# Four-layer graph stack on 4096 nodes: first row tiles loaded one by one, six tiles of a later pass moved between two blocks

### What does this kernel compute?

```python
h = relu(layernorm(x));  x = x + A_rownorm @ h @ W_in + A.T_rownorm @ h @ W_out   # both read pass 0
h = relu(layernorm(x));  x = x + (A.T @ h) * inv_colsum                           # pass 1
h = relu(layernorm(x));  x = x + concat([h, A @ h]) @ W2                          # pass 2
h = relu(layernorm(x))
x1 = silu((A @ h) @ W3 + b)                                                       # pass 3
x  = x + silu((A @ x1) @ W3 + b)                                                  # pass 4
```

### Which lines change?

It has three parts. At the start, the first four row tiles are loaded by four transfers of 0.5 MB in place of two of 1 MB, behind x group 0 and ahead of x group 1; the product with row tile 0 stands ahead of the first transposes; 22 matmuls of the identity with itself stand ahead of that; the normalise steps of x groups 1 and 2 move into the first four tiles ("first quarters") of slab 0. In the list of visits, tiles 0 to 5 of visit 7 (pass 3, chunk 0, block 0) move between block 2 and block 3 of visit 4, the products get other PSUM tensors (SUMS, with psQ for visit 5), and where a tile opens the sum of the next pass, its product for the own pass comes first. The steps of the normalise chain stand later in the programs.

```diff
+    WARM = 22
+        AHEAD = 6
+        moved = [tile for tile in TILES if tile[0] == 7 and tile[1] < AHEAD]
+        TILES = [tile for tile in TILES if tile not in moved]
+        ahead = TILES.index((4, 3 * TS))
+        TILES[ahead:ahead] = moved
+        FIRST = [min(n for n, tile in enumerate(TILES) if tile[0] == v) for v in range(len(VISITS))]
+        END = [max(n for n, tile in enumerate(TILES) if tile[0] == v) + 1 for v in range(len(VISITS))]
+        SUMS = [1, 0, 1, 0, 1, 2, 1, 0, 1, 0, 1, 0]
...
-        LAST1 = dict(AFTER1, add=(11, 12), stats=(13, 14), aggregate=(15, 16), norm=(20, 21), split=(21, 22))
+        LAST1 = dict(AFTER1, add=(11, 12), stats=(13, 14), aggregate=(15, 16), norm=(21, 23), split=(22, 25))
...
-                      norm=(17, 19), split=(18, 20))
+                      norm=(19, 21), split=(20, 22))
...
-        SOONER = dict(STEPS2, rows=(1, 2), add=(3, 4), stats=(4, 6), aggregate=(5, 8), norm=(8, 11),
-                      split=(9, 12))
+        SOONER = dict(STEPS2, rows=(2, 3), add=(4, 5), stats=(6, 7), aggregate=(7, 9), norm=(11, 13),
+                      split=(12, 14))
...
-            return psT if v % 2 == 0 else psP
+            return (psP, psT, psQ)[SUMS[v]]
...
+            def load_first(r):
+                sp.dma_start(raw[:, r // 2, r % 2, :], adj_t[:, r, 0:WIDE]
+                             ).then_inc(head_in[r // 2] if r % 2 == 0 else raw_in[r // 2], 16)
...
+            for r in range(4):
+                load_first(r)
             sp.dma_start(x[:, BANK:WIDE].rearrange("p (t d) -> p t d", d=P), x_t[:, GT:TS, :]).then_inc(x_loaded[1], 16)
-            load_super(0, 0, guard=False)
             sp.dma_start(x[:, WIDE:2 * WIDE].rearrange("p (t d) -> p t d", d=P), x_t[:, TS:2 * TS, :]).then_inc(x_loaded[2], 16)
+            load_super(0, 1, guard=False)
...
             def slab(J, first=False, last=False):
                 natural_lo(J, 0)
                 if first:
-                    split_h(1, pt[:, BANK:2 * BANK], LN0 + 1, True)
+                    split_h(0, pt[:, 0:BANK], LN0, True)
+                    natural_lo(J, 1)
+                    for step in (0, 1):
+                        first_step(1, step)
...
+                    if first and q == 0:
+                        first_step(1, 3)
+                    if first and q == 1:
+                        split_h(1, pt[:, BANK:2 * BANK], LN0 + 1, True)
+                    if first and I == 0 and u >= 1:
+                        first_step(2, (0, 1, 3)[u - 1])
...
-            for g, step in ((0, 0), (0, 1), (1, 0), (1, 1), (0, 3), (1, 3)):
-                first_step(g, step)
-            split_h(0, pt[:, 0:BANK], LN0, True)
+            for step in (0, 1, 3):
+                first_step(0, step)
...
+                        if first and q == 0:
+                            transposes(0, 0)
...
-            transposes(0, 0)
+            for n in range(WARM):
+
+                pe.matmul(psE[:, 0, 0:P], ident[:, :], ident[:, :], start=True, stop=True)
             slab(0, first=True)
...
+                    if k // TS in both and not opens:
+                        next_pass()
...
+                    end = tile_product(k, place2(n), first, last, None if v == 5 else chunks_done(sum_before(v)),
+                                       product_of(v), w_hi, w_lo)
+                    if k // TS in both and opens:
+                        end = next_pass()
+                    end.then_inc(a_used, 1)
```

More of the change, by code:

```diff
@@ L115, in gnn_stack_kernel @@
         raw_in = [sem(f"raw_in{s}") for s in range(NRAW)]
+        head_in = [sem(f"head_in{s}") for s in range(2)]
         keep_in = sem("keep_in")
@@ L256, in gnn_stack_kernel @@
         TILES = [(v, J * TS + j) for v, visit in enumerate(VISITS) for J in visit[2] for j in range(TS)]
-        END = [sum(TS * len(visit[2]) for visit in VISITS[:v + 1]) for v in range(len(VISITS))]
+        AHEAD = 6
[6 more added lines that the diff above has]
+        SUMS = [1, 0, 1, 0, 1, 2, 1, 0, 1, 0, 1, 0]
         LAST2 = 3
@@ L326, in product_of, with sum_before @@
         def product_of(v):
-            return psT if v % 2 == 0 else psP
+            return (psP, psT, psQ)[SUMS[v]]
+        def sum_before(v):
+            return max((w for w in range(v) if SUMS[w] == SUMS[v]), default=v - 2)
         def chunk_sum(oc):
@@ L380, in slab @@
                     if I + 1 < SUP:
-                        load_super(J, I + 1, guard=not (first and I == 0))
+                        if not (first and I == 0):
+                            load_super(J, I + 1, guard=True)
                     elif not last:
@@ L558, in natural_hi @@
                 g = J * SLOTS + q
-                if q % 2 == 0:
+                if first and q in (0, 2):
+                    act.wait_ge(head_in[q // 2], 16)
+                elif q % 2 == 0 or first and q < 4:
                     act.wait_ge(*nat_landed(J, q))
@@ L569, in slab @@
                 if first:
-                    split_h(1, pt[:, BANK:2 * BANK], LN0 + 1, ACT.Relu)
+                    split_h(0, pt[:, 0:BANK], LN0, ACT.Relu)
+                    natural_hi(J, 1, first)
                 if not first:
@@ L581, in slab @@
                     u = q % 4
-                    if q + 1 < SLOTS:
+                    if q + 1 < SLOTS and not (first and q == 0):
                         natural_hi(J, q + 1, first)
@@ L605, in slab @@
                         split_group(1, q // 4 - 3)
-                    if first and q % 4 == 1 and 1 <= q // 4 <= NG - 2:
+                    if first and q % 4 == 1 and q // 4 <= NG - 2:
                         n = q // 4 + 1
                         split_h(n, pt[:, n % 2 * BANK:(n % 2 + 1) * BANK], LN0 + n, ACT.Relu)
-            split_h(0, pt[:, 0:BANK], LN0, ACT.Relu)
             slab(0, first=True)
@@ L863, in slab @@
                         add_q(J, I - 1, first)
-                    if first and I + 2 < NG:
+                    if first and q == 0:
[4 more added lines that the diff above has]
+                        first_step(2, (0, 1, 3)[u - 1])
+                    elif first and 0 < I and I + 2 < NG:
                         first_step(I + 2, u)
@@ L1165, in transposes @@
                     pe.wait_ge(*nat_landed(J, q + 2))
+                    if J == 0 and q == 0:
+                        for h in range(2):
+                            pe.wait_ge(head_in[h], 16)
                 for b in range(2):
@@ L1285, in _ @@
                     p, c, Js, both = VISITS[v]
-                    first, last = n == END[v] - TS * len(Js), n == END[v] - 1
+                    first, last = n == FIRST[v], n == END[v] - 1
                     if k % GT == 0:
@@ L1290, in _, with next_pass @@
                     pe.wait_ge(a_lo, base(2) + n + 1)
-                    if k // TS in both:
+                    opens = len(both) > 0 and n == END[v] - TS * len(both)
+                    def next_pass():
                         if k % GT == 0:
                             pe.wait_ge(hs_lo, split_count(p + 1, k))
-                        opens = n == END[v] - TS * len(both)
                         if opens and v == BOTH[0]:
@@ L1301, in _ @@
                             pe.wait_ge(part_out, 2 * BOTH.index(v))
+                        if opens and v == 6:
+                            pe.wait_ge(p_out, 2 * chunks_done(5))
                         u_hi, u_lo = (g_hi, g_lo) if p == 2 else (h_hi, h_lo)
-                        both_banks(psQ, place2(n), u_hi[:, k * P:(k + 1) * P], u_lo[:, k * P:(k + 1) * P], opens, last)
+                        return both_banks(psQ, place2(n), u_hi[:, k * P:(k + 1) * P], u_lo[:, k * P:(k + 1) * P],
+                                          opens, last)
+                    if k // TS in both and not opens:
+                        next_pass()
                     w_hi, w_lo = (g_hi, g_lo) if p == 3 else (h_hi, h_lo)
-                    tile_product(k, place2(n), first, last, chunks_done(v - 2),
-                                 product_of(v), w_hi, w_lo).then_inc(a_used, 1)
+                    if first and v == 5:
+                        pe.wait_ge(part_out, 2 * (BOTH.index(3) + 1))
+                    end = tile_product(k, place2(n), first, last, None if v == 5 else chunks_done(sum_before(v)),
[3 more added lines that the diff above has]
+                    end.then_inc(a_used, 1)
                 if n < T:
```

### Where does the old version spend its time?

One profiled execution on the slowest core, in us unless ns is written; L12 is line 12 of the kernel. 1 busy time (PEld: TensorE's weight loads), 2 busy tenths in 40 slices (PEclk: granted clock), 3 DMA queues, 4 the chain that ended last, 5 costly groups with the idle time before them and its releaser, 6 DMA issues.

```text
span 1261.6 us, 16312 instructions
## 1 busy us (share of the span) xinstructions
PE 1226.7 (97%) x6080; PEld 1022.0 (81%) x6080; DVE 977.8 (78%) x1262; ACT 891.6 (71%) x1474; POOL 124.6 (10%) x164
## 2 busy tenths in 40 slices
PE   5999999999999999999999999999998999999998
PEld 4888888888888887878887777888887888888886
DVE  6998777787777888998998978565647946449887
ACT  5777777777777888788887787565546735448774
POOL 1000000000000223203213211010101000000000
PEclk9999999999999999999999999999999999999999
DMA  8877777878878978999999989675756867658794
GB/s 284 296 293 290 282 269 277 290 267 296 302 285 292 342 290 295 324 343 333 334 331 327 335 309 334 243 290 201 250 185 234 320 229 297 251 215 318 277 390 167
DMA packets 116655, 362.17 MB, mean 287 GB/s; under 512 B 5728, under 2 KB 12640, under 8 KB 116576
## 3 DMA queue, kind: packets, MB, share of 16 engines
q1 hardware_dynamic: 112352, 359.03, 78.6%
q10 hardware_dynamic: 4224, 2.10, 0.6%
HBM read 291.90 MB, written 69.21 MB: 286 GB/s over the span
## 4 chain that ended last, share of the span: by engine, by line
PE 83%; DVE 8%; ACT 3%; POOL 2%; issue 1%; DMA 1%; SPq 0%; ACTq 0%; POOLq 0%; DVEq 0%
PE psP L1126 20%; PE psT L1126 11%; PE psP L1128 10%; PE psT L1172 8%; PE psQ L1126 6%; PE psT L1128 5%; PE psQ L1100 4%; PE psQ L1102 4%; PE psQ L1101 4%; PE psQ L1128 3%; PE psE L1137 2%; DVE lo L1012 2%; DVE lo L1041 2%; DVE stats L764 1%; DVE lo L888 1%
## 5 line engine op out<-in xcount | busy, mean ns | idle before, releaser
L1041 DVE TENSOR_TENSOR lo<-raw,hi 128x1024 fp32r<-128x1024 f32 x231 | 277.9, 1227 | 119.2 <-ACT hi L703 118.6
L703 ACT ACTIVATE hi<-raw 128x1024 fp32r<-128x1024 f32 x231 | 241.0, 1057 | 129.7 <-PE psP L1128 76.6
L888 DVE TENSOR_TENSOR lo<-stage,hi 128x1024 fp32r<-128x1024 f32 x128 | 156.2, 1220 | 70.3 <-ACT hi L598 69.4
L1126 PE MATMUL psP<-hi,h_hi 128*128 128x512 f32 x496 | 166.3, 416 | 4.4 <-DVE lo L1041 1.9
L828 DVE TENSOR_TENSOR lo<-raw,hi 128x1024 fp32r<-128x1024 f32 x128 | 155.7, 1217 | 6.0 <-ACT hi L564 6.0
L590 ACT ACTIVATE stage<-psT 128x512 f32<-128x512 f32 x256 | 148.9, 587 | 8.8 <-PE psT L1172 8.2
L1126 PE MATMUL psP<-lo,h_hi 128*128 128x512 f32 x496 | 154.1, 392 | 0.0
L1128 PE MATMUL psP<-hi,h_lo 128*128 128x512 f32 x496 | 153.1, 390 | 0.0
L1172 PE MATMUL psT<-ident,raw 128*128 128x128 f32 x1024 | 134.5, 274 | 13.3 <-DMA raw<-in_adj_dram 13.3
L598 ACT ACTIVATE hi<-stage 128x1024 fp32r<-128x1024 f32 x72 | 76.2, 1058 | 98.4 <-PE psQ L1102 98.1
L1172 PEld LDWEIGHTS psT<-ident,raw 128*128 128x128 f32 x1024 | 119.8, 141 | 29.6 <-issue 13.5
(11 more groups left out here) (194 smaller groups left out, 2008.6 us busy)
## 6 DMA issues: line engine op xcount, KB each, us to landing
raw<-adjT_scratch SPq DMA_DIRECT2D x144, 1024.0 KB, 5.1
raw<-in_adj_dram SPq DMA_DIRECT2D x124, 1024.0 KB, 7.6
adjT_scratch<-stage SPq DMA_DIRECT2D x64, 1024.0 KB, 5.4
keep<-in_adj_dram SPq DMA_DIRECT2D x4, 1024.0 KB, 11.5
keep<-adjT_scratch SPq DMA_DIRECT2D x3, 1024.0 KB, 4.8
out_dram<-x ACTq DMA_DIRECT2D x8, 256.0 KB, 4.5
acc<-adjT_scratch SPq DMA_DIRECT2D x1, 1024.0 KB, 8.3
x<-in_x_dram SPq DMA_DIRECT2D x2, 256.0 KB, 3.2
```

The costliest lines, as they stand in the source:

```text
L703: act.activation(hi_at(place2(n)), tile2(n), ACT.Copy).then_inc(a_hi, 1)
L888: dve.tensor_tensor(lo_t, t_dst(q), f32(hi_t), ALU.subtract).then_inc(t_lo, 1)
L1041: dve.tensor_tensor(lo_at(place2(n)), tile2(n), f32(hi_at(place2(n))), ALU.subtract).then_inc(a_lo, 1)
L1126: pe.matmul(dst[:, b, :], wh, m[:, half[b]], start=opens, stop=False)
```

### How long did it take before?

| what | value |
|---|---|
| median of 3 runs | 1259.96 us |
| profiled execution, its own time | 1263.41 us |
| its span | 1261.6 us |
| TensorE (PE) busy | 1226.7 us (97%) |
| VectorE (DVE) busy | 977.8 us (78%) |
| ScalarE (ACT) busy | 891.6 us (71%) |
| mean DMA rate | 287 GB/s |
| mean granted TensorE clock | 0.998 of full |

### What happened to the run time?

New time over old: 0.9928, so faster.

The changed kernel takes 1250.99 us (median of 5 runs, 1248.54 to 1253.2) against 1259.99 us (5 runs, 1258.78 to 1261.59). The ratio is 0.9928, with a 95% interval of 0.9912 to 0.9944: it is 9.0 us, or 0.72%, faster.

What follows compares the result with a forecast made beforehand. TensorE was taken to bound the kernel, busy 1226.7 of 1261.6 us; start -4 + 1 and pass 3 -5.8 + 1 sum to -7.8 us, giving 1252.2 us, range 1248.5 to 1256.5 us.

Steps and rivals of the forecast that it cites:

- Pass 3: Six moved tiles between block 2 and block 3's split remove the g_lo wait and its clock dip: 5.8 us gained.
- The 1 us given back: In pass 3, 38 single tiles in a row with VectorE busy, and a possibly late copy at visit 7: 1 us lost.
- the feared shortage of VectorE over 38 single tiles: Saturated VectorE falls behind, TensorE waits over 8 us for lo: about 1263 us; chance 0.04 for slower by over 0.2%.
- Start: At the kernel's start, transposes and product 0 done at about 13.6 rather than 17.6 us: 4 us earlier, 1 us back.
- VectorE's added work: At the kernel's start, VectorE takes over x groups 1 and 2 in the same microseconds: 1 us given back.

Runs made afterwards that it cites:

- later steps alone: The kernel before with only the later normalise and split steps of LAST1 and STEPS2: 1261.28 us against 1263.64 us, ratio 0.9973.
- start alone: The kernel before with only single row tile loads, identity matmuls and moved normalise steps at the start: 1261.15 us against 1263.64 us, ratio 0.9983.

### Why the prediction came out right, and with which sizes

The kernel got 9.0 us faster (1259.99 to 1250.99 us), forecast was 7.8 us to 1252.2 us. The main cause, and half of the gain (4.5 us), is the one that was forecast for pass 3: the wait of TensorE for a late block is filled with other tiles. That the total came so close is in part luck, since a term that was left out and terms that were mis-sized work against each other.

**Pass 3: right.** TensorE had waited 4.0 us for the low part of block 3 of the layer's input (g_lo; ScalarE makes the high part `hi` of every operand and VectorE the low part `lo`) and then worked for some microseconds at 1.2 GHz. The forecast was that six moved tiles fill the gap: 5.8 us gained, 1 us given back, 4.8 in all. The traces show 4.5 us: the excess over the steady pace (the breaks between matmul starts, summed over the region) fell from 6.95 us (mean of three kernels without the move) to 2.5. Pass 3's part alone made the kernel 5.9 us faster (2.8 to 9.2). With the whole change kept and only the tiles left where they were, the wait came back at 6.2 us, longer than before, with the granted clock at 0.50 over the 5 us in which it ended, and the excess was 9.9 us. So the move is the cause, and the later chain by itself lengthens the wait. The 1 us given back was put down to VectorE and to a late copy; what was left are two breaks of 0.7 and 0.8 us, together 1.5 us, at the first moved tile (954.6 us, where the trace names no engine that TensorE waited for) and at the return to block 3 (963.7 us, after 0.67 us of waiting for lo). Beyond that the feared shortage of VectorE over 38 single tiles did not come, though it was busy 10.00 of 10 us.

**Start: right in its mechanism, 0.6 us too large, with both of its terms too small.** Forecast were 4 us from starting product 0 before the transposes at the full clock, less 1 us for VectorE's added work, so 3 us. Product 0 and the first transposes were done, and the second group of transposes began, at 17.6, 17.1 and 16.7 us in three kernels with the old start and at 12.2, 12.3 and 12.4 us in three with the new one: 4.8 us earlier and not 4. Matmul 100, by which the start is over, began at 32.8, 32.3 and 32.9 us with the old start and at 29.3, 29.7 and 31.7 us with the new: 2.4 us on the average. So 2.4 us were given back and not 1. VectorE stood in its program at the normalise step of x group 1, whose transfer had been put behind the row tiles (its statistics began at 11.45 us, when it had landed), and the low part of row tile 2 stood behind it. TensorE waited 1.3, 1.3 and 2.4 us there, and after the 2.4 us its clock fell as well, which is why that execution gained only 1.1 us. With this step one tile later the wait fell to 0.2 us, but 0.9 us came back at the next tile. Without the identity matmuls the second group of transposes began at 14.0 us, so these give 1.7 us of the 4.8; in the time of the whole kernel their part could not be told from nothing. What the finer loading and what the new order of the work gives was not tried apart.

**The later steps of passes 1 and 2: missed.** The forecast gave them nothing. Alone they made the kernel 3.4 us faster (1.3 to 5.6). The mechanism is that ScalarE takes the normalise step in program order, and if GpSimd's factors are late it stands, its hi is late, and TensorE runs dry; a later place leaves more slack. In the traces GpSimd's part varies from execution to execution, so kernels have to be compared where it took alike: where none of the chain's GpSimd instructions took over 2.0 us, the breaks behind the first two chains of pass 2 came to 5.7 us with the old steps (mean of three) and to 1.5 us with the later ones (mean of three at each chain), 4.2 us less. Where one took 4.7 or 5.9 us the breaks are back with the later steps too, and over all traces, the long ones and a slower chip among them, the later steps are only 1.4 us ahead (mean 5.3 against 6.7 us). These long ones stand in three of the five traces with the later steps and in none of the three with the old; whether the steps have a part in that is open.

**The sum.** 4.5 and 2.4 us are 6.9; with the 3.4 us (1.3 to 5.6) that the later steps gave alone it is 10.3 us, with a range of 8.2 to 12.5, and measured were 9.0 us, with an interval of 7.1 to 11.1. The forecast's 7.8 us lacked the last term and had 0.9 us too much in the other two; the two errors pull in opposite directions. The profiled pair shows 12.9 us of span, 3.9 more than the medians: 1.7 us came from pass 1, where no line was changed, and 5.3 us from the beginning of pass 2, where the later steps gave 3.4 us on the average.

### What carries over to other kernels?

When one product needs a block that a long chain of small steps makes, give TensorE tiles of a later product that need only what is there already; size the stock of them by the wait (here 8 us of tiles against 4.0 us), and check that moving the chain itself does not lengthen the wait. When data is loaded in another order, go through the programs of the engines that run in order and look for the first step that needs what now comes last: everything behind it waits too. And profile one region that the change does not touch: its scatter between executions says how far a pair of traces can be trusted.

### What did the runs show of the hardware?

The negation, a GpSimd instruction on 128 x 4 numbers, took 0.23 us when VectorE stood idle and up to 5.86 us while VectorE did its subtractions of two 128 x 1024 tensors from SBUF without a gap; it ended 0.09 us after the last of them. In the kernel before, the product of mean and factor took 2.69 us at 673.35 and 0.20 us at 677.80, and ended at 676.04 where VectorE's row of three subtractions ended at 675.97. The Trainium skill, GPSIMD Engine Reference, section Specifications, says that GpSimd shares its SBUF interfaces with VectorE and contends with VectorE instructions that have two SBUF inputs; the traces agree. That the sharing is the reason was not tested by a run of its own; what is seen is that the two coincide. At the same place of the program it was the second instruction of the chain that took long in one trace (5.86 us) and the third in others (1.97 us).

The scatter in pass 1, in a region with the same code in all eight kernels, goes with these long instructions. Where one chain had a pair of 2.9 and 3.6 us, the excess was 5.3 us (three kernels); where no instruction took over 1.98 us, it was 2.2 us (two); with one of 2.69 us in the kernel before it was 3.9 us, as it was without the identity matmuls with a pair of 2.25 and 3.58 us (4.0 us); and with three such pairs, without the moved tiles, it was 8.9 us, part of it at the low clock. Why an execution gets the one or the other is open.

TensorE's clock fell to 1.2 GHz after waits of 4.0 and 6.2 us in pass 3, and once at the start after a wait of 2.4 us; after waits of 1.3 us at the same place it stayed up. At the beginning of pass 2, after a wait of 2.7 us, it fell in one run (mean 0.97 over 700 to 750 us, without the moved tiles) and not in another (1.00, with the later steps alone). In pass 1, after a wait of 2.4 us at about 676 to 680 us, it fell in one run too (mean 0.89 over 675 to 690 us, without the moved tiles) and stayed at 1.00 in two (start alone, later steps alone). So the length of the wait alone does not say here whether the clock falls, nor what it costs: after the same wait of 4.0 us in pass 3 it was 0.95 over 970 to 975 us in the kernel before, and with the later steps alone it was still 0.51 over the 5 us behind the wait (965 to 970), which is why that trace has 7.7 us of excess there and not 6.6. After the fall, pairs of 512-column matmuls started 0.86 us apart, against 0.45 us at 2.4 GHz. The Trainium skill, TensorE: Matmul & The Clock Gate, Part 1, describes the same two states, half rate when the engine was idle and full rate when it was busy; the traces agree on both levels.
